# Last network of a fused four-layer model: one pipeline for routing, shared expert and sends, with fixed regions per expert

## The chip, the cores and the metric

The kernel runs on one core of a Trainium2 chip. The metric is the device time of one execution in microseconds. TensorE's clock is granted at one of two levels, 1.2 and 2.4 GHz; a granted clock of 0.50 in a row is the lower level throughout, 1.00 the upper.

## What is computed

Images and text become 32 x 324 tokens of 128 numbers. Two attention layers and two networks of experts follow, each added to its input. The change touches the last network (the first one, with 64 experts, stays as it is):

```
xn = layernorm(h)                                   # 32 x 324 tokens, 128 numbers each
wts, idx = top_k(xn @ gate_w.T, 1)                  # one of E = 8 experts per token
wts = softmax(wts)                                  # one value, so 1
y = w2[idx] @ (silu(w1[idx] @ xn) * (w3[idx] @ xn)) * wts      # I = 512
y = y + gelu(xn @ sw1.T) @ sw2.T                    # the shared expert, 512 wide
out = h + y
```

## The kernel before

The program is written engine by engine: each engine's list of instructions, with its waits on semaphores, is laid out by hand, unrolled, and nothing reorders it. A phase ends in a barrier. An image is 324 tokens, three tiles of R = 108 rows; `h` stays in SBUF. The phases that matter, in order of time:

- **Mixing**, `mix0` (line 2010). 41 pairs of tiles. POOL gathers rows of the first network's results by indirect DMA (line 2105), 208 of them at a pace of 5.3 per turn, and computes one reciprocal root per pair (line 2112). PE transposes (line 2128), ACT copies the result out (line 2157). In turn 1 POOL fills a tile of blanks (lines 2115 and 2116), and ACT, before its first turn, waits for it and stores it 23 times (line 2146) over the whole of `xs1`, the table from which the last network's experts read their tokens. A blank's token number is 2^20, which the final store drops.
- **Routing**, `route` (line 898), after the second attention. In turns of one image: DVE takes mean and variance (lines 1044, 1050), POOL the reciprocal root (lines 969, 972), DVE normalises (line 1037), PE transposes (line 1001), ACT copies (line 1018), PE multiplies by the gate (line 986), DVE takes maximum, index and mask (lines 1057 to 1077), and PE counts with two products (lines 994 and 995) how many tokens of each expert stand before each token. SP stores the normalised tokens and their transposes to HBM (lines 943, 945).
- **Lists**, `lists` (line 1104): DVE turns the counts into blocks of 128 tokens and the expert that owns each of the 92 blocks; SP stores that list and reads it back as one row (lines 1170, 1172).
- **Scatter**, `scatter` (line 1176): per image SP loads transposes, a slice of the experts' weights and the normalised tokens (lines 1222 to 1225); PE runs the shared expert's up (line 1265) and down products (line 1255) around ACT's Gelu (line 1285); DVE places each token (lines 1304 to 1318) and adds shared result and `h` into the row (line 1326); POOL sends the image's three tiles of rows, 260 numbers each, to their places in `xs1` by indirect DMA (line 1239). The experts' blocks lie one behind the other, so a place is known only when all tokens are counted.
- **Experts**, `experts` (line 1331): SP loads blocks at fixed addresses (line 1387), eight buffers ahead; PE reads the owner from the list; POOL stores each result row by token number (line 1489).

In `pads` (line 429), which another stage uses, SP reads an address from SBUF into a register before each store (line 438).

Of the kernel before, what the change touches and what calls it, by code (L numbers as in the profile page):

```python
# [31 lines left out]
D = 128  # L32
# [384 lines left out]
assert CAP >= max(GROUPS) * TOK + 128  # L417
BLOCKS = [-(-((n * TOK * 8 + 64 * 127) // 128) // 4) * 4 for n in GROUPS]
# [458 lines left out]
def ffn(nc, g, d, f):  # L877


    with Phase(nc, f"ffn{f.layer}") as own:  # L880
        r = Shared()
        r.top = own.sb("top", [R, NTILE, 8])
        r.expert = own.sb("expert", [R, NTILE, 8])
        r.pos = own.sb("pos", [R, NTILE, f.K], I32)
        r.counts = own.sb("counts", [128, TT, f.E])
        r.expert_row = own.sb("expert_row", [1, f.blocks], I32)
        r.w = own.sb("experts", [128, f.E * f.W])
        r.s_w = own.sem("experts_in")
        with Phase(nc, f"rank{f.layer}") as ranks:
            r.rank = ranks.sb("rank", [R, NTILE, f.E])  # L890
            r.iota = ranks.sb("iota", [R, f.E])
            route(nc, g, d, f, r)
            lists(nc, g, d, f, r)
            scatter(nc, g, d, f, r)
        experts(nc, g, d, f, r)


def route(nc, g, d, f, r):

    U = 4  # L900
    STAT, NORM, GATE, RANK = 0, 1, 2, 3
    E = f.E
    with Phase(nc, f"route{f.layer}") as ph:
        gate = ph.sb("gate", [D, E])
        before = ph.sb("before", [R, R], BF16)
        ones = ph.sb("ones", [R, 128], BF16)
        stats = [ph.sb(f"stats{j}", [R, TT, 6]) for j in range(U)]
# [3 lines left out]
        xn = [ph.sb(f"xn{j}", [R, TT, D]) for j in range(U)]  # L911
        xnT = [ph.sb(f"xnT{j}", [D, TOK]) for j in range(U)]
        logits = [ph.sb(f"logits{j}", [R, TT, E]) for j in range(U)]
        rep = ph.sb("replaced", [R, TT, E])
        top8 = [ph.sb(f"top8_{j}", [R, TT, 8]) for j in range(U)]
        where = ph.sb("where", [R, TT, 8], U32)
        mask = [ph.sb(f"mask{j}", [R, TT, E], BF16) for j in range(U)]
        total = ph.sb("gate_total", [R, NTILE])
# [3 lines left out]
        psC = ph.ps("psC", [128, 512])  # L922
        s_w, s_set = ph.sem("weights_in"), ph.sem("constants_set")
        s_stats, s_mv, s_veps, s_rstd, s_xn = (ph.sem(n) for n in ("stats", "mv", "veps", "rstd", "xn_written"))
        s_turned, s_xnT, s_gated, s_logits = (ph.sem(n) for n in ("turned", "xnT_written", "gated", "logits"))
        s_kept, s_first = ph.sem("top_kept"), ph.sem("first_taken")
        s_top, s_where, s_expert, s_rep, s_mask = (ph.sem(n) for n in ("top", "where", "expert", "replaced", "mask"))
        s_rankps, s_rank, s_count = ph.sem("rank_multiplied"), ph.sem("rank_written"), ph.sem("counts_added")
        s_exp, s_soft = ph.sem("gates_exp"), ph.sem("softmax_step")
        s_xn_out = [ph.sem(f"xn_out{j}") for j in range(U)]  # L930
        s_xnT_out = [ph.sem(f"xnT_out{j}") for j in range(U)]
        top_all = r.top[:, :, 0:f.K]

        with nc.Block() as block:
            @block.sync
            def _(sp):
                sp.dma_start(gate[:], d["gate" + str(f.layer)]).then_inc(s_w, 16)

                def body(m, j):
                    a = lagged(m, j, NORM, U)  # L940
                    if a:
                        wait(sp, s_xn, 3 * a.i + 3)
                        sp.dma_start(d["xf"][:, bass.ds(a.i * R, R), :].rearrange("t p e -> p t e"), xn[a.j][:]).then_inc(s_xn_out[a.j], 16)
                        wait(sp, s_xnT, a.i + 1)
                        sp.dma_start(d["xnT"][bass.ds(a.i, 1)].rearrange("o e t -> (o e) t"), xnT[a.j][:]).then_inc(s_xnT_out[a.j], 16)
                turns(sp, U, RANK, body)
                for j in range(U):
                    sp.wait_ge(s_xn_out[j], 16 * B // U)
                    sp.wait_ge(s_xnT_out[j], 16 * B // U)

            @block.gpsimd
            def _(pool):
                pool.memset(ones[:], 1.0).then_inc(s_set, 1)
                pool.memset(before[:], 1.0).then_inc(s_set, 1)
                pool.memset(r.counts[:], 0.0).then_inc(s_set, 1)
                pool.iota(r.iota[:], pattern=[[1, E]], base=0, channel_multiplier=0,
                          allow_small_or_imprecise_dtypes=True).then_inc(s_set, 1)
                pool.wait_ge(s_set, 4)
# [4 lines left out]
                def body(m, j):  # L963
                    a = lagged(m, j, STAT, U)
                    if a:
                        wait(pool, s_mv, 3 * a.i + 3)
                        wait(pool, s_rstd, a.i - 1)
                        stand(pool, g)
                        pool.tensor_scalar(veps[a.j][:], mv[a.j][:, :, 1], EPS, None, ALU.add).then_inc(s_veps, 1)
                        wait(pool, s_veps, a.i + 1)  # L970
                        wait(pool, s_xn, 3 * (a.i - 1))
                        pool.tensor_tensor(rstd[a.j][:], veps[a.j][:], g.minus_half[0:R, 0:TT], ALU.pow).then_inc(s_rstd, 1)
                turns(pool, U, RANK, body)

            @block.tensor
            def _(pe):
                pe.wait_ge(s_w, 16)
                pe.wait_ge(s_set, 5)

                def body(m, j):  # L980
                    a = lagged(m, j, GATE, U)
                    if a:
                        wait(pe, s_xnT, a.i + 1)
                        wait(pe, s_logits, a.i)
                        for t in range(TT):
                            mm = nc.tensor.matmul(psG[0:R, t * E:(t + 1) * E], xnT[a.j][:, t * R:(t + 1) * R], gate[:], start=True, stop=True)
                        mm.then_inc(s_gated, 1)
                    a = lagged(m, j, RANK, U)
                    if a:
                        wait(pe, s_mask, a.i + 1)  # L990
                        wait(pe, s_rank, a.i)
                        wait(pe, s_count, a.i)
                        mk = mask[a.j][:].rearrange("p t e -> p (t e)")
                        nc.tensor.matmul(psR[0:R, 0:TT * E], before[:], mk, start=True, stop=True)
                        nc.tensor.matmul(psC[:, 0:TT * E], ones[:], mk, start=True, stop=True).then_inc(s_rankps, 1)
                    a = lagged(m, j, NORM, U)
                    if a:
                        wait(pe, s_xn, 3 * a.i + 3)
                        wait(pe, s_xnT, a.i)
                        for t in range(TT):  # L1000
                            mm = nc.tensor.transpose(psT[:, t * R:(t + 1) * R], xn[a.j][:, t, :], g.ident[0:R, 0:R])
                        mm.then_inc(s_turned, 1)
                turns(pe, U, RANK, body)

            @block.scalar
            def _(act):
                def body(m, j):
                    a = lagged(m, j, GATE, U)
                    if a:
                        wait(act, s_gated, a.i + 1)  # L1010
                        wait(act, s_rep if f.K > 1 else s_where, 3 * (a.i - 1))
                        nc.scalar.copy(logits[a.j][:].rearrange("p t e -> p (t e)"), psG[0:R, 0:TT * E]).then_inc(s_logits, 1)
                    a = lagged(m, j, NORM, U)
                    if a:
                        wait(act, s_turned, a.i + 1)
                        wait(act, s_gated, a.i - 1)
                        wait(act, s_xnT_out[a.j], 16 * a.m)
                        nc.scalar.copy(xnT[a.j][:], psT[:, 0:TOK]).then_inc(s_xnT, 1)
                turns(act, U, RANK, body)
                act.wait_ge(s_soft, 1)  # L1020
                nc.scalar.activation(top_all, top_all, ACT.Exp).then_inc(s_exp, 1)

            @block.vector
            def _(dve):
                dve.wait_ge(s_set, 5)

                def tile1(t3, i, t):
                    return t3[:, bass.ds(i * TT + t, 1), :].rearrange("p o e -> p (o e)")

                def body(m, j):  # L1030
                    a = lagged(m, j, NORM, U)
                    if a:
                        wait(dve, s_rstd, a.i + 1)
                        wait(dve, s_turned, a.i - 1)
                        wait(dve, s_xn_out[a.j], 16 * a.m)
                        for t in range(TT):
                            nc.vector.tensor_scalar(xn[a.j][:, t, :], tile1(g.h, a.i, t), mv[a.j][:, t, 0:1], rstd[a.j][:, t:t + 1],
                                                    ALU.subtract, ALU.mult).then_inc(s_xn, 1)
                    a = lagged(m, j, STAT, U)
                    if a:  # L1040
# [1486 lines left out]
```

## Time and profile before

| | |
|---|---|
| median of 3 runs | 3237.22 us (3229.59 to 3241.77) |
| profiled execution | 3233.17 us, span 3231.4 us |
| instructions | 58513 |
| PE busy | 2629.7 us, 81% |
| DVE busy | 1977.3 us, 61% |
| POOL busy | 1703.5 us, 53% |
| ACT busy | 1247.2 us, 39% |

Busy shares are averages over stages with different limits; the stage's own rows say what bounds it. "Idle before" in a row, in square brackets, is the time for which that engine stood before the instruction, and the arrow says what ended it. PEld is PE's loading of weights, which overlaps its products. SPq and ACTq are those engines' issuing of DMAs.

### The profile page before, as it was taken

Reading aid. Unit: us, or ns where it says so; the run is one execution under the profiler, and the core shown is the slowest. Engines: PE = TensorE matmul, PEld = TensorE weight load, DVE = VectorE, ACT = ScalarE, POOL = GpSimd, SP = SyncE. Lnnn points to the kernel's source line nnn. Section 1 sums busy time; section 2 is a strip of 40 time slices with the busy share of each in tenths; the row PEclk is TensorE's granted clock in tenths of the full one; section 3 lists DMA queues with packets and bytes.
Section 4 is the critical chain, followed back from the end, with each engine's and each line's share of the span. In section 5 each row is a group of like instructions: output and inputs, shape, how many; then the busy total and the mean of one; then the engine's idle time right before and its main releaser. Section 6 shows DMA issues by size and latency. Waiting matters only on the chain. (4 is left out here: it accounts for less than half of the span.)

```text
span 3231.4 us, 58513 instructions
## 1 busy us (share of the span) xinstructions
PE 2629.7 (81%) x16150; PEld 1954.4 (60%) x16150; DVE 1977.3 (61%) x6572; ACT 1247.2 (39%) x2512; POOL 1703.5 (53%) x1872
## 2 busy tenths in 40 slices
PE   5868888888884499999999999366669865988998
PEld 5654555554452388899999988122239754665665
DVE  4766787878775145657887788355545584223554
ACT  1222555555553143344444444122235411322222
POOL 4760377777750577417775777578830032552332
PEclk9996887878776699999999999677779956998999
DMA  6876466677653967646665665633323323542221
GB/s 193 255 224 100 108 153 147 159 171 173 140 137 67 281 191 214 189 138 180 184 180 165 181 181 162 215 100 100 98 79 108 92 93 93 149 135 59 64 63 40
DMA packets 603621, 465.45 MB, mean 144 GB/s; under 512 B 120803, under 2 KB 560177, under 8 KB 602288
## 3 DMA queue, kind: packets, MB, share of 16 engines
q1 hardware_dynamic: 401320, 267.70, 31.7%
q0 software_dynamic: 51584, 101.15, 11.4%
q10 hardware_dynamic: 150408, 92.86, 9.9%
q8 instruction: 147, 2.41, 0.3%
q14 instruction: 162, 1.33, 0.1%
HBM read 245.73 MB, written 216.40 MB: 143 GB/s over the span
## 5 line engine op out<-in xcount | busy, mean ns | idle before, releaser
L1999 POOL DMA_INDIRECT weights_ring<-ys,ffn_pos x448 | 442.6, 988 | 257.9 <-issue 129.6
L595 POOL DMA_INDIRECT xs<-front_rows,front_rpos x448 | 434.3, 969 | 268.0 <-issue 135.7
L796 DVE TENSOR_REDUCE front_negmax<-front_psN 108x1 f32<-108x324 f32 x768 | 328.5, 484 | 154.3 <-PE front_psN L647 149.6
L1768 PE MATMUL exp_psH<-weights_experts,exp_xT 128*128 x1688 | 409.2, 386 | 4.8 <-DVE exp_hid L1935 2.6
L1768 PEld LDWEIGHTS exp_psH<-weights_experts,exp_xT 128*128 128x128 f32 x1688 | 309.3, 193 | 43.9 <-issue 8.8
L722 ACT ACTIVATE front_probs<-front_psS 108x972 f32<-108x972 f32 x256 | 250.9, 980 | 168.3 <-PE front_psS L625 162.2
L1935 DVE TENSOR_TENSOR exp_hid<-exp_hid,exp_psH 128x512 f32<-128x512 f32 x211 | 144.3, 684 | 225.4 <-ACT exp_hid L1820 222.5
L1986 POOL DMA_INDIRECT xs<-weights_ring,ffn_pos x208 | 203.4, 978 | 105.4 <-issue 65.9
L647 PE MATMUL front_psN<-front_k_stack,front_q_stack 96*108 96x324 bf16 x768 | 204.0, 369 | 66.4 <-DVE front_context L835 30.2
L2105 POOL DMA_INDIRECT mix_got<-ys,ffn_pos x208 | 204.3, 982 | 59.2 <-issue 57.6
L1784 PE MATMUL exp_psY<-weights_experts,exp_hidT 128*128 x1688 | 225.2, 276 | 2.1 <-DVE exp_hidT L1940 1.6
L625 PE MATMUL front_psS<-front_q_stack,front_k_stack 98*108 98x324 bf16 x768 | 186.2, 360 | 32.2 <-ACT front_probs L722 23.8
L1784 PEld LDWEIGHTS exp_psY<-weights_experts,exp_hidT 128*128 128x128 f32 x1688 | 206.4, 193 | 4.5 <-issue 4.3
L1489 POOL DMA_INDIRECT out_h<-exp_y,exp_to x92 | 89.3, 971 | 221.8 <-DVE exp_y L1479 215.7
L647 PEld LDWEIGHTS front_psN<-front_k_stack,front_q_stack 96*108 96x108 bf16 x768 | 105.9, 150 | 161.8 <-issue 61.4
L1820 ACT ACTIVATE exp_hid<-exp_psH 128x512 f32<-128x512 f32 x211 | 126.2, 598 | 186.9 <-PE exp_psH L1768 186.4
L1815 ACT COPY exp_xT<-exp_psX 128x512 f32<-128x512 f32 x211 | 123.7, 586 | 191.3 <-PE exp_psX L1753 73.6
L1753 PE MATMUL exp_psX<-ident,exp_x 128*128 128x128 f32 x844 | 129.5, 277 | 77.7 <-DMA exp_x<-xs 57.7
L1826 ACT COPY exp_y<-exp_psY 128x512 f32<-128x512 f32 x211 | 123.8, 587 | 149.7 <-PE exp_psY L1784 145.8
L1422 PE MATMUL exp_psH<-ffn_experts,exp_xT 128*128 x368 | 175.3, 599 | 0.0
L1977 DVE SCALAR_TENSOR_TENSOR ffn_h<-weights_ring,ffn_gates,ffn_h 128x128 f32<-128x128 f32 (+1 forms) x448 | 157.8, 352 | 25.9 <-DMA weights_ring<-ys,ffn_pos 14.0
L612 PE MATMUL front_psO<-front_probs,front_v 108*32 108x324 f32 x1536 | 167.1, 585 | 0.3 <-ACT front_probs L722 0.3
(296 smaller groups left out, 5505.3 us busy)
## 6 DMA issues: line engine op xcount, KB each, us to landing
exp_x<-xs SPq DMA_DIRECT2D x844, 64.0 KB
ys<-exp_y ACTq DMA_DIRECT2D x211, 256.0 KB
emb_patches<-in_patches SPq DMA_DIRECT2D x32, 588.0 KB, 6.2
front_q_stack<-q_scratch SPq DMA_DIRECT2D x192, 81.0 KB
front_k_stack<-k_scratch SPq DMA_DIRECT2D x192, 81.0 KB
weights_experts<-in_exp ACTq DMA_DIRECT2D x8, 1536.0 KB, 8.2
xs<-mix_blank ACTq DMA_DIRECT2D x23, 520.0 KB, 6.9
exp_x<-xs SPq DMA_DIRECT2D x92, 130.0 KB
```

The lines of the kernel that those rows point to most:

```text
L595: pool.indirect_dma_start(d["xs0"][tile.group], bass.IndirectOffsetOnAxis(ap=rpos[j][0:tile.rows, k:k + 1], axis=0), rows[j][0:tile.rows, ...
L612: mm = nc.tensor.matmul(psO[32 * r:32 * r + 32, 0:TOK], vone[a % U][:, c, 4 * half + r, :], probs[half][:, r, c, :], start=(c == 0), stop= ...
L625: mm = nc.tensor.matmul(psS[0:R, c, 0:TOK], k_st[mixi % U][:, k, c * R:(c + 1) * R], q_st[mixi % U][:, k, :], start=True, stop=True)
L647: nc.tensor.matmul(psN[0:R, t, 0:TOK], q_st[score % U][0:SK, k, t * R:(t + 1) * R], k_st[score % U][0:SK, k, :], start=True, stop=True).th ...
L722: nc.scalar.activation(probs[k // 4][:, k % 4], psS[0:R, :, 0:TOK], ACT.Exp, scale=0.25).then_inc(s_exp, 1)
L796: nc.vector.tensor_reduce(negmax[score % 2][:, t, k:k + 1], psN[0:R, t, 0:TOK], AX.X, ALU.max, negate=True).then_inc(s_max, 1)
L1422: mm = nc.tensor.matmul(psH[n][:, k, :], xT[n][:], w[:, bass.ds(at[0] + k * I, I)], start=True, stop=True)
L1768: mm = nc.tensor.matmul(psH[a % 2][:, b // 2, (b % 2) * 2 * I:(b % 2 + 1) * 2 * I], xT[a % 2][:, b * 128:(b + 1) * 128], w[:, bass.ds(at[b ...
L1784: mm = nc.tensor.matmul(psY[:, b * D:(b + 1) * D], hidT[a % 2][:, b * 128:(b + 1) * 128], w[:, bass.ds(at[b] + 2 * I, D)], start=True, sto ...
L1986: pool.indirect_dma_start(d["xs0"][NG - 1], bass.IndirectOffsetOnAxis(ap=r.pos[0:tile.rows, tile.n, k:k + 1], axis=0), r.ring[0:tile.rows, ...
L1999: pool.indirect_dma_start(got[u % S][0:tile.rows, k, :], None, d["ys0"][t], bass.IndirectOffsetOnAxis(ap=r.pos[0:tile.rows, tile.n, k:k + ...
L2105: pool.indirect_dma_start(got[u % S][0:tile.rows, k, :], None, d["ys0"][NG - 1], bass.IndirectOffsetOnAxis(ap=r.pos[0:tile.rows, tile.n, k ...
```

## The change

`scatter` goes, and `route` takes its work in. Each expert gets a fixed region of `CAP1` = 32 x 324 + 128 rows in `xs1`, so a token's place is known as soon as the images before it are counted. The new loop has 37 turns. In turn n, image n has its statistics taken (STAT), image n-1 is normalised and transposed (NORM), n-2 multiplied by the gate and by the shared expert's first matrix (GATE), n-3 ranked, placed and multiplied by the second matrix (RANK), n-4 added up (READ), n-5 sent (SEND). ACT normalises instead of DVE, straight into the row that is sent, in seven buffers. On DVE a reduction, comparisons and a table of numbers replace maximum and index; the gate's value is computed by POOL's second power. Nothing of the normalised tokens is stored. Three PSUM buffers take the up products, two the down products.

The blank rows go, in `mix0` too: after all sends, `lists` writes 128 rows of pads behind each expert's last token, at addresses that SP reads from SBUF, and one dead block of pads stands behind the last region. The list has a second row, the address of each block, which SP reads into a register before each of the experts' loads.

```diff
-        with Phase(nc, f"rank{f.layer}") as ranks:
-            r.rank = ranks.sb("rank", [R, NTILE, f.E])
-            r.iota = ranks.sb("iota", [R, f.E])
-            route(nc, g, d, f, r)
-            lists(nc, g, d, f, r)
-            scatter(nc, g, d, f, r)
+        route(nc, g, d, f, r)
+        lists(nc, g, d, f, r)
         experts(nc, g, d, f, r)
...
-    STAT, NORM, GATE, RANK = 0, 1, 2, 3
+    STAT, NORM, GATE, RANK, READ, SEND = range(6)
+    TURNS = B + SEND
...
 def _(sp):
+    share = f.E * f.W // B
+    for i in range(B):
+        wait(sp, s_xnT, i)
+        sp.dma_start(r.w[:, i * share:(i + 1) * share], d["exp" + str(f.layer)][:, i * share:(i + 1) * share]).then_inc(r.s_w, 16)
+    sp.dma_start(xs[E * CAP1:E * CAP1 + 128, :], r.pad[:]).then_inc(s_dead, 16)
+    sp.wait_ge(s_dead, 16)
...
 def _(pool):
+    for n in range(TURNS):
+        a = of(n, SEND)
+        if a is not None:
+            pool.wait_ge(s_h, a + 1)
+            pool.wait_ge(s_gate, a + 1)
+            pool.wait_ge(s_id, a + 1)
+            pool.wait_ge(s_pos, a + 1)
+            for t in range(TT):
...
+        a = of(n, STAT)
+        if a is not None:
+            pool.wait_ge(s_mv, TT * (a + 1))
...
+            pool.tensor_tensor(rstd[a % U][:], veps[a % U][:], g.minus_half[0:R, 0:TT], ALU.pow).then_inc(s_rstd, 1)
+        a = of(n, GATE)
+        if a is not None:
+            pool.wait_ge(s_over, a + 1)
++                        pool.tensor_tensor(soft[a % U][:], euler[:], over[a % U][:], ALU.pow).then_inc(s_soft, 1)
...
 def _(pe):
+    def up(a, c):
...
+    def down(a, t):
...
+    for n in range(TURNS):
+        norm, a, pick = of(n, NORM), of(n, GATE), of(n, RANK)
+        if a is not None:
+            pe.wait_ge(s_xnT, a + 1)
+            wait(pe, s_logits, a)
...
+                mm = nc.tensor.matmul(psG[0:R, t * E:(t + 1) * E], xnT[a % U][:, t * R:(t + 1) * R], gate[:], start=True, stop=True)
...
+        if pick is not None:
+            pe.wait_ge(s_mask, pick + 1)
...
+            nc.tensor.matmul(total, ones[:], mk, start=True, stop=True).then_inc(s_rankps, 1)
+        if a is not None:
...
+            for c in range(3):
+                up(a, c)
+        if pick is not None:
+            pe.wait_ge(s_hid, NC * pick + NC)
+            wait(pe, s_h, pick - 1)
+            down(pick, 0)
+        if a is not None:
+            up(a, 3)
+        if pick is not None:
+            down(pick, 1)
+        if norm is not None:
+            pe.wait_ge(s_xn, TT * (norm + 1))
+            wait(pe, s_xnT, norm)
...
+                mm = nc.tensor.transpose(psT[:, t * R:(t + 1) * R], rows[norm % V][:, t, 0:D], g.ident[0:R, 0:R])
+        if pick is not None:
+            down(pick, 2)
...
 def _(act):
+    for n in range(TURNS):
+        norm, a = of(n, NORM), of(n, GATE)
+        if a is not None:
+            act.wait_ge(s_gated, a + 1)
...
+            nc.scalar.copy(logits[a % U][:].rearrange("p t e -> p (t e)"), psG[0:R, 0:TT * E]).then_inc(s_logits, 1)
+        for c in range(NC):
+            if a is not None:
+                hidden(a, c)
+            if norm is not None and c < TT:
+                if c == 0:
+                    act.wait_ge(s_shift, norm + 1)
+                    act.wait_ge(s_rstd, norm + 1)
+                    wait(act, s_sent[norm % V], 16 * TT * (norm // V))
+                    nc.scalar.copy(rows[norm % V][:, :, 2 * D:2 * D + 1], ids[:, norm * TT:(norm + 1) * TT].unsqueeze(2)).then_inc(s_id, 1)
+                nc.scalar.activation(rows[norm % V][:, c, 0:D], g.h[:, norm * TT + c, :], ACT.Identity, bias=shift[norm % U][:, c:c + 1],
+                                     scale=rstd[norm % U][:, c:c + 1]).then_inc(s_xn, 1)
+        if norm is not None:
+            act.wait_ge(s_turned, norm + 1)
...
+            nc.scalar.copy(xnT[norm % U][:], psT[:, 0:TOK]).then_inc(s_xnT, 1)
...
 def _(dve):
+    for n in range(TURNS):
...
+            dve.wait_ge(s_rankps, a + 1)
...
+                nc.vector.tensor_tensor(now[:, t + 1, :] if t < TT - 1 else then[:, 0, :], now[:, t, :], total[:, t * E:(t + 1) * E],
...
+            dve.wait_ge(s_soft, a + 1)
...
+            dve.wait_ge(s_down, a + 1)
...
+            dve.wait_ge(s_logits, a + 1)
...
 def _(sp):
+    for kind in range(2):
+        sp.dma_start(d["owner"][kind].unsqueeze(1), entry_i[0:N, kind:kind + 1]).then_inc(s_out, 16)
+    for lo in range(0, E, 4):
+        _, starts = nc.values_load_multi_w_load_instructions(
+            begin[0:1, lo:lo + 4], engines=[mybir.EngineType.SP], min_val=0, max_val=E * CAP1 - 128,
...
+        for at in starts:
+            sp.dma_start(d["xs" + str(f.layer)][bass.ds(at, 128), :], r.pad[:]).then_inc(s_padded, 16)
+    sp.wait_ge(s_out, 32)
+    sp.dma_start(r.list[:].rearrange("o (k n) -> o k n", n=N), d["owner"].unsqueeze(0)).then_inc(s_in, 16)
     sp.wait_ge(s_in, 16)
...
-def scatter(nc, g, d, f, r):
...
-            sp.dma_start(x[a.j][:], xs[a.i * 128:(a.i + 1) * 128, :]).then_inc(s_x[a.j], 16)
+            _, at = nc.values_load_multi_w_load_instructions(
+                r.list[0:1, f.blocks + a.i:f.blocks + a.i + 1], engines=[mybir.EngineType.SP],
...
+            sp.dma_start(x[a.j][:], xs[bass.ds(at[0], 128), :]).then_inc(s_x[a.j], 16)
...
-        if n == 1:
-            pool.memset(blank[:, :, 0:2 * D], 0.0).then_inc(s_blank, 1)
-            pool.memset(blank[:, :, 2 * D:], 2.0 ** 20).then_inc(s_blank, 1)
...
-    act.wait_ge(s_blank, 2)
-    for lo in range(0, FFN1.rows, 512):
-        act.dma_start(d["xs1"][lo:lo + 512, :].rearrange("(p m) e -> p (m e)", p=128), blank[:].rearrange("p m e -> p (m e)")).then_inc(s_blanked, 16)
...
-    act.wait_ge(s_blanked, 16 * (FFN1.rows // 512))
...
-    d["xnT"] = dram("xnT_scratch", (B, D, TOK))
-    d["xf"] = dram("xn_flat", (TT, B * R, D))
-    d["xs1"] = dram("xs1", (FFN1.rows, WIDE))
+    d["xs1"] = dram("xs1", (FFN1.E * CAP1 + 128, WIDE))
```

## Rows read from the trace of the kernel before

**Rows 1.** Stretches; columns: length, busy PE, PEld, DVE, ACT, POOL (instructions), PEclk, DMA share, GB/s
```profile
2571.90:2698.00 126.10, 73.75 (x352) 57.97 (x352) 101.95 (x741) 19.84 (x65) 36.37 (x69) 0.50 0.27 85
...
2711.50:2910.00 198.50, 171.36 (x1024) 125.11 (x1024) 50.24 (x320) 57.76 (x129) 95.04 (x101) 0.97 0.50 143
...
2921.00:3231.00 310.00, 294.49 (x1564) 199.19 (x1564) 148.13 (x368) 80.56 (x185) 89.30 (x92) 0.97 0.20 58
```

**Rows 2.** Timeline of one image in the routing stage, around 2640 us
```profile
2637.64 0.80 PE L1001 MATMUL route_psT<-ident,route_xn 108*128 108x108 f32 x3 [0.43 <-DVE route_xn L1037]
...
2638.48 0.43 ACT L1018 COPY route_xnT<-route_psT 128x324 f32<-128x324 f32 x1 [1.99 <-PE route_psT L1001]
...
2638.96 1.25 PE L986 MATMUL route_psG<-route_gate,route_xnT 128*108 128x8 f32 x6 [0.52 <-ACT route_xnT L1018]
...
2639.99 0.18 DVE L1083 TENSOR_TENSOR rank_rank<-route_psR,ffn_counts 108x24 f32<-108x24 f32 x1
...
2641.09 0.67 DVE L1044 BATCH_NORM_STATS2 route_stats<-h 108x6 f32<-108x128 f32 x3
```

**Rows 3.** Timeline of one image in the scatter stage, around 2805 us
```profile
2802.98 2.67 PEld L1255 LDWEIGHTS scat_psY<-scat_shared_out,scat_hid 128*108 128x108 f32 x24 [1.04 <-ACT scat_hid L1285]
...
2806.44 0.99 ACT L1285 ACTIVATE scat_hid<-scat_psA 128x324 f32<-128x324 f32 x2 [3.51 <-PE scat_psA L1265]
...
2808.66 0.98 POOL L1239 DMA_INDIRECT xs<-scat_rows,ffn_pos  x1 [0.30 <-issue]
```

**Rows 4.** The tile of the rows that are sent, over the whole trace
```profile
L1239 POOL DMA_INDIRECT xs<-scat_rows,ffn_pos x96: 982/986/1133, 2725.7 to 2909.2; - x96
...
L1326 DVE TENSOR_TENSOR scat_rows<-scat_psY,h x32: 556/558/559, 2724.2 to 2905.1; 108x384 f32<-108x384 f32 x32
```

**Rows 5.** Timeline across the end of the scatter stage into the experts
```profile
2909.17 0.98 POOL L1239 DMA_INDIRECT xs<-scat_rows,ffn_pos  x1 [0.30 <-issue]
2920.80 26.77 SPq L1387 DMA_DIRECT2D exp_x<-xs  x13
...
2936.75 1.88 PE L1422 MATMUL exp_psH<-ffn_experts,exp_xT 128*128 x4
```

**Rows 6.** Timeline across the lists between routing and scatter
```profile
2698.17 0.14 POOL L1123 IOTA lists_block_no<- 128x1 f32 x1 [10.47 <-ACTq L1120]
...
2702.35 0.25 SPq L1170 DMA_DIRECT2D owner_scratch<-lists_owner_i  x1
2707.90 0.22 SPq L1172 DMA_DIRECT2D ffn_expert_row<-owner_scratch  x1
...
2711.53 1.77 SPq L1211 DMA_DIRECT2D scat_shared_out<-in_sw  x4
```

**Rows 7.** Timelines of the first turns of the mixing stage
```profile
2054.25 0.97 POOL L2115 MEMSET mix_blank<- 128x1024 f32 x1
...
2055.30 21.25 ACTq L2146 DMA_DIRECT2D xs<-mix_blank  x17
...
2084.81 0.37 ACT L2157 COPY mix_nxT<-mix_psT 128x256 f32<-128x256 f32 x1 [48.09 <-issue]
...
2093.81 1.04 POOL L2112 TENSOR_TENSOR mix_rstd<-mix_veps,minus_half 128x4 f32<-128x4 f32 x1 [16.34 <-DVE mix_veps L2207]
```

**Rows 8.** Waits in the mixing stage, 2044 to 2393 us
```profile
POOL mix_rstd L2112 <- DVE mix_veps L2207: 25.4, 3, 16.3
```

**Rows 9.** The tile of the routing stage's rstd
```profile
L972 POOL TENSOR_TENSOR route_rstd<-route_veps,minus_half x32: 878/879/888, 2574.6 to 2686.8; 108x3 f32<-108x3 f32 x32
```

**Rows 10.** Groups by line and form: the normalising activation of the mixing stage
```profile
L2161 ACT ACTIVATE mix_hx<-ffn_h,mix_bias,mix_scale 128x128 f32<-128x128 f32 x82 | 35.8, 483 | 0.0
```

**Rows 11.** Timeline of the start of the routing stage
```profile
2572.88 0.68 DVE L1044 BATCH_NORM_STATS2 route_stats<-h 108x6 f32<-108x128 f32 x3 [1.70 <-POOL route_before L960]
...
2575.48 0.86 DVE L1037 TENSOR_SCALAR route_xn<-h,route_mv,route_rstd 108x128 f32<-108x128 f32 x3 [1.46 <-POOL route_rstd L972]
```

**Rows 12.** Timeline of SP in the front stage: pads from register addresses
```profile
700.49 4.33 SPq L438 DMA_DIRECT2D xs<-zero  x8
```

More of the change, by code:

```diff
@@ L960, in _ @@
+                pool.memset(r.pad[:, 2 * D:], 2.0 ** 20).then_inc(s_set, 1)
+                for j in range(V):
+                    pool.memset(rows[j][:, :, 2 * D:], 0.0).then_inc(s_set, 1)
+                pool.wait_ge(s_set, 9 + V)
                 pool.affine_select(out=before[:], in_=before[:], compare_op=ALU.is_ge, fill=0.0, base=-1,
                                    pattern=[[1, R]], channel_multiplier=-1).then_inc(s_set, 1)
[L963 to L972, printed above, removed]
@@ L975, in _ @@
+                for j in range(V):
+                    pool.wait_ge(s_sent[j], 16 * TT * len(range(j, B, V)))
             @block.tensor
             def _(pe):
+                pe.wait_ge(s_set, SETS)
                 pe.wait_ge(s_w, 16)
[L978 to L984, printed above, removed]
+                def up(a, c):
+                    q = NC * a + c
+                    wait(pe, s_hid, q - 2)
+                    nc.tensor.matmul(psA[q % 3][0:f.shared[c], 0:TOK], w_in[:, LO[c]:LO[c] + f.shared[c]], xnT[a % U][:],
+                                     start=True, stop=True).then_inc(s_in, 1)
@@ L1019, in _, with hidden @@
-                turns(act, U, RANK, body)
-                act.wait_ge(s_soft, 1)
-                nc.scalar.activation(top_all, top_all, ACT.Exp).then_inc(s_exp, 1)
+                act.wait_ge(s_set, SETS)
+                def hidden(a, c):
+                    q = NC * a + c
+                    act.wait_ge(s_in, q + 1)
+                    wait(act, s_down, a - 1)
+                    nc.scalar.activation(hid[a % U][0:f.shared[c], c, :], psA[q % 3][0:f.shared[c], 0:TOK], f.act_shared).then_inc(s_hid, 1)
@@ L1143, in _ @@
                 step(nc.vector.tensor_scalar(nblk[:], nblk[:], 1.0, None, ALU.max))
+                step(nc.vector.tensor_scalar(skip[:], nblk[:], -128.0, float(CAP1), ALU.mult, ALU.add))
                 step(nc.vector.tensor_copy(run[0][:, pad:], nblk[:]))
@@ new lines, in _ @@
+                for kind in range(2):
[3 more added lines that the diff above has]
+                        begin[0:1, lo:lo + 4], engines=[mybir.EngineType.SP], min_val=0, max_val=E * CAP1 - 128,
+                        skip_runtime_bounds_check_because="a count from zero on top of the expert's first row")
+                    for at in starts:
+                        sp.dma_start(d["xs" + str(f.layer)][bass.ds(at, 128), :], r.pad[:]).then_inc(s_padded, 16)
```

459 lines of the change are left out of this document (153 added, 306 removed).

## Prediction

> **What bounds the kernel now.** The median of the three runs is 3237.22 us; the profiled execution took 3233.17 us with a span of 3231.4, so 1.8 us lie around the span. I make the sum against 3233.17, which is 0.13% under the median.
>
> I first cut the trace into stretches, because the busy shares of the whole span mix stages with different limits. Three stretches are touched after the attention [rows 1]: routing takes 126.1 us at a granted clock of 0.50 (1.2 GHz) with DVE busy for 102; the shared expert with the sends takes 198.5 us at 0.97 (2.4 GHz) with PE busy for 171; the experts, 310 us, have PE busy for 294. So one stage is bound by DVE while PE is slow and four tenths idle, the next by PE while DVE is idle three quarters of the time: the two have complementary engines.
>
> Within a stage I read one image. In routing its PE instructions are three transposes of 0.80 and six gate instructions of 1.25 [rows 2]. In the next stage 24 weight loads pace the down products in 2.67 us, PE then stands until ACT has the hidden values [rows 3], and an image comes every (2905.1 - 2724.2) / 31 = 5.84 us [rows 4]. POOL's three sends start 0.98 + 0.30 = 1.28 us apart [rows 3], 3.8 us per image, and wait for DVE in between. From the last send to the first load of the experts 10.6 us pass [rows 5]; the lists between the two stages take 2698.17 to 2711.53 = 13.4 us, 5.5 of them one small store that is read back [rows 6].
>
> One more place is touched, far earlier. At the start of the mixing stage ACT issues 23 stores of blank rows before any of its own work, and its first copy comes at 2084.8, after 48 us; POOL, which issues gathers, stands for 16.34 us because of it [rows 7]. All its waits of that kind in the stage sum to 25.4 us in three pieces [rows 8], so between the start and the tail POOL never stops: it bounds the stage, and time taken off its start moves everything behind it.
>
> **The change, part by part.** *Mixing stage.* The stores and their two memsets go. ACT can answer the first transposes at once, so POOL's 16.34 us go, and 0.97 us of memset with them: **-17.2 us**. Nothing after the start hides it, since POOL does the same gathers in any case. Bounds: 0, if another wait fills the hole, and -18.
>
> *One pipeline per image.* The period P of a turn is the largest of four engine sums, all per image.
> PE: the gate and the transposes at 2.4 GHz cost half of their rows at 1.2 GHz, 0.63 and 0.40 [rows 2]; two rank products are priced like two of the gate's six instructions, 0.21; the down products cost 2.67 [rows 3]; the up products are eight instructions, and four with 512 columns take 1.88 us with the last one's tail [rows 5], so about 0.43 each and 0.27 with 324 columns, together 2.2. Sum 6.1.
> POOL: three sends 3.8, one added power for the gate value beside the one for rstd, 0.88 each [rows 9], the small addition and semaphores 0.35: sum 5.9. Its sends stand ahead of the next image's rstd; DVE's shift and ACT's normalisation wait for that, but a turn later.
> ACT: four activations at 0.55 (a pair takes 0.99 [rows 3], and a semaphore), three normalisations at about 0.44 start to start (0.48 each, overlapped [rows 10]), the copy of 0.43 [rows 2], two small copies 0.4: sum 4.4.
> DVE: some sixteen small operations at 0.18 to 0.22 with their semaphores [rows 2], statistics 0.67 [rows 2], their aggregation about half of that, the sum of 0.56 [rows 4]: about 5.
> So PE sets the turn, POOL close behind. PE's own order covers ACT: the last product group of 0.87 us (a third of 2.67) stands between the transposes and the next gate, while ACT needs 0.43 and two semaphores for its copy. I add 0.3 us for the groups where PE has to pass a wait: **P = 6.4**, with bounds 5.9 (POOL alone, everything covered) and 7.5 (a chain like the present one, where 5.84 stands for PE work of 4.9).
>
> *From the stage's start to the experts' first load*, now 2571.9 to 2920.8 = 348.9 us [rows 1, 5]. Set-up: DVE starts 1.0 us in [rows 11]; seventeen constants instead of five hold all engines, +1.1 (estimate, bounds 0.5 and 3). Filling: turn 0 is 2.6 us (statistics to normalisation [rows 11]); turn 1, normalisation 1.5, transposes 0.8, copy 0.43 and semaphores, 3.4; turn 2, at 1.2 GHz with a first gate and four up products, 6.5. Together 14.6. Then 31 turns at 6.4 are 198.4. Behind them POOL still has three images of sends, 3 x 3.8 = 11.5. The 10.6 us from the last send to the next stage [rows 5] stay, now ahead of the lists; I take that gap as the price of leaving a stage whose last work is POOL's sends; the lists stay at 13.4 [rows 6] with as many DVE steps. SP gets a second small store and eight pad stores from register addresses; eight such cost 4.33 us of issue [rows 12], beside the 5.5 us for which the list's round trip waits, but the read-back is queued behind 1 MB of pads: +2 (bounds 0, if covered, and +6). The experts' first load waits for one register load more, +0.5; later ones are issued eight blocks ahead of PE, which bounds the stage.
> Sum: 14.6 + 198.4 + 11.5 + 10.6 + 15.4 + 0.5 = 251.0, against 348.9: **-97.9 us**.
>
> *At nothing:* 64 stores and 64 loads of normalised tokens leave SP and the DMA queues, hidden now under engine work at a DMA share of 0.27 and 0.50 [rows 1]. Only the first loads' latency at the scatter stage's start was visible, and that stretch is inside the 348.9. SP keeps the weight slices, one per image, with most of a turn to spare.
>
> Total: 3233.2 - 17.2 - 97.9 = **3118 us**.
>
> **The rivals.** *A: POOL becomes the bound, 0.14.* POOL must do two powers and three sends in each turn while DVE is busy nearly throughout. If it is held up by DVE, five of whose small operations (0.18 us each) have both inputs in SBUF, its sum is 5.9 + 0.9 = 6.8 and P about 6.9 to 7.3; 31 x 0.5 to 0.9 later: 3133 to 3146. Against it: the power takes 878 to 888 ns in all 32 cases [rows 9], with DVE busy beside it. By the Trainium skill (SBUF — State Buffer, Who interferes with whom) a VectorE instruction with two SBUF inputs and a GpSimd instruction that reads SBUF exclude each other, and the later one waits. By that rule POOL's sum would be 6.8; this trace's narrow spread doesn't show it.
>
> *B: the mixing stage gives its gain back, 0.09.* If gathers arrive no faster because POOL runs into the four buffers, the 17.2 us stay: 3135. Against it: in the steady part it doesn't wait [rows 8].
>
> *C: the merge doesn't overlap, 0.04.* A wait closes a loop across turns (say the rank product at the head of PE's turn, for DVE's mask, with all products queued behind it), and each turn takes what the two stages take now, 126.1 / 32 + 5.84 = 9.8: 31 x 3.4 more, 3223, which can't be told from no change. The two depths of buffer and the order on each engine, read side by side, show no such loop.
>
> *D: slower, 0.03.* The granted clock stays at its lower level, as it does now in the stage with the gate and the transposes [rows 1]. There PE is busy for 58% of the time. At 1.2 GHz PE's 6.1 us become 12: 31 x 5.8 more, 3298. It decides where the stalls are so many that the clock falls in every turn; P must pass about 10.1 for the whole to be slower. Against it: at 171 of 198.5 us busy the clock is 0.97 [rows 1], and the new turn is fuller. The Trainium skill (TensorE: Matmul & The Clock Gate, Part 1) has the throttled state as the default, released by sustained activity; by that rule the denser turn is granted 2.4 GHz, and the trace agrees with both stages.
>
> **How the numbers follow.** The forecast has 0.70: 3118, its own range 3100 (P = 5.9, which takes off 15, and small gains) to 3135 (P = 6.9). A and B lie up to 3146 and, together, 3160; so 3100 to 3160 leaves out C, D and a little at either end. A measurement of this kernel tells about 0.5% (16 us) from no change: forecast, A and B are faster by more, 0.93; C is the same, 0.04; D is slower, 0.03.
>
> **What would show it.** In the profile of the changed kernel: no idle time of POOL's rstd in the first turns of mixing; a steady distance of 6.4 us between the sums that fill the rows, with a clock of 0.95 or more over the stage; PE busy above 90% there and its largest idle before the transposes or the gate; 10 us between the last send and the first list step; experts unchanged at 310. Wrong would be: POOL without a gap in every turn at a period of 6.8 or more (A), a mixing stage that ends when it does now (B), two engines waiting for each other in turn at a period above 9 (C), a clock of 0.5 to 0.8 (D).

## The result, and the profile after

The changed kernel takes 3095.82 us (median of 4 runs, 3091.45 to 3106.65) against 3234.31 (4 runs, 3229.59 to 3241.77): a ratio of 0.9583, 95% interval 0.9559 to 0.9608. The sign of the forecast held, and so did its account of the mixing stage; the engine that sets the new turn was not the one that it named. 3095.8 lies 22 us under the predicted 3118 and just outside the range of 3100 to 3160.

Its profiled execution was its longest run (3106.65 us, span 3104.9). In that one, by stretch (us; each ends where the next begins):

| stretch | before | predicted | after |
|---|---|---|---|
| to POOL's first power in mixing | 2053.2 | same | 2055.3 |
| mixing, first to last power | 326.1 | 308.9 | 306.8 |
| to routing's start | 192.6 | same | 192.7 |
| routing's start to the experts' first load | 348.9 | 251.0 | 239.2 |
| experts | 310.6 | 310 | 310.9 |

So the stretch that was to take 251 us took 239, mixing 2 us less than predicted, and the front, the same code in both, was 2 us late. The changed kernel's stages, with columns and stretches as in [rows 1] (routing with the sends cut into filling, steady part and tail; then the lists and the experts):

```profile
2554.80:2575.00 20.20, 12.89 (x72) 10.08 (x73) 7.25 (x47) 9.93 (x27) 7.82 (x27) 0.75 0.19 57
2575.00:2750.00 175.00, 174.47 (x1278) 151.59 (x1278) 107.74 (x676) 99.93 (x295) 144.73 (x172) 1.00 0.31 90
2750.00:2774.30 24.30, 3.13 (x30) 2.92 (x28) 2.64 (x14) 0.00 (x0) 10.65 (x12) 0.65 0.17 51
2774.30:2794.00 19.70, 0.00 (x0) 0.00 (x0) 3.32 (x21) 0.00 (x0) 0.09 (x1) 0.50 0.59 55
2794.00:3104.90 310.90, 294.60 (x1564) 199.28 (x1564) 148.21 (x368) 80.43 (x185) 89.30 (x92) 0.97 0.21 58
```

In the steady part the granted clock is 1.00 (2.4 GHz) where routing had 0.50, and PE counts as busy throughout. But PE is not what sets the turn. POOL's timeline of one turn there (the last bracket is the idle time before the row):

```profile
2692.04 0.26 POOL L995 TENSOR_SCALAR route_veps<-route_mv 108x3 f32<-108x3 f32 x1
2692.38 0.89 POOL L999 TENSOR_TENSOR route_rstd<-route_veps,minus_half 108x3 f32<-108x3 f32 x1
2693.25 0.84 POOL L1004 TENSOR_TENSOR route_soft<-route_euler,route_over 108x3 f32<-108x3 f32 x1
2694.32 1.10 POOL L989 DMA_INDIRECT xs<-route_rows,route_pos  x1 [0.22 <-issue]
2695.72 0.99 POOL L989 DMA_INDIRECT xs<-route_rows,route_pos  x1 [0.31 <-issue]
2697.02 0.99 POOL L989 DMA_INDIRECT xs<-route_rows,route_pos  x1 [0.30 <-issue]
2698.04 0.26 POOL L995 TENSOR_SCALAR route_veps<-route_mv 108x3 f32<-108x3 f32 x1
```

In this turn POOL waits for nobody: 6.00 us from one small addition to the next, filled by one addition, two powers and three sends with their issue. Others wait for POOL; DVE does so 2.0 us in each turn (waits between 2600 and 2740 us: total, times, longest):

```profile
DVE route_shift L1107 <- POOL route_rstd L999: 44.6, 23, 2.0
```

The 31 distances between the sums that fill the rows are 5.75 six times, then 5.99 on average over 22, and 4.36, 4.70 and 1.29 at the end, where there are no new images. In mixing POOL's wait for DVE [rows 8] is down to one piece, at the tail:

```profile
POOL mix_rstd L2027 <- DVE mix_veps L2115: 8.1, 1, 8.1
```

Behind the sends come the gap [rows 5] and the lists [rows 6]:

```profile
2774.24 0.14 POOL L1190 IOTA lists_block_no<- 128x1 f32 x1 [10.96 <-ACTq L1187]
...
2778.41 0.66 SPq L1232 DMA_DIRECT2D owner_scratch<-lists_entry_i  x2
2779.87 4.43 SPq L1238 DMA_DIRECT2D xs<-ffn_pad  x8
2786.47 0.28 SPq L1240 DMA_DIRECT2D ffn_list<-owner_scratch  x1
2793.98 3.63 SPq L1304 DMA_DIRECT2D exp_x<-xs  x5
```

The timelines leave out what stands in an engine's queue without keeping it busy. By line, the trace shows most of the gap: at the end of the sending stage POOL's queue has a DRAIN, an instruction for which the stage's barrier waits (its length in ns and its start in us, before and after):

```profile
L1206 POOLq DRAIN  x1: 7882/7882/7882, 2912.2 to 2912.2; - x1
```
```profile
L950 POOLq DRAIN  x1: 7891/7891/7891, 2765.4 to 2765.4; - x1
```

In the changed kernel POOL's last send ends at 2763.3, and POOL's wait for the landing of its sends 1.8 us later; then come 7.9 us of DRAIN, to 2773.3, and 0.9 us of barrier and clearing of semaphores.

### The profile page after: what moved, and what is told of

It is laid out like the page before. It is cut to its first block and busy times, and to the rows that moved or that the text cites. A ratio compares the mean times of both kernels' runs of the same rounds, so it can differ in the third digit from the quotient of the medians.

```text
span 3104.9 us, 58524 instructions
## 1 busy us (share of the span) xinstructions
PE 2567.7 (83%) x16150; PEld 1930.6 (62%) x16150; DVE 1943.9 (63%) x6247; ACT 1278.2 (41%) x2639; POOL 1731.6 (56%) x1909
## 5 line engine op out<-in xcount | busy, mean ns | idle before, releaser
L724 ACT ACTIVATE front_probs<-front_psS 108x972 f32<-108x972 f32 x256 | 250.7, 979 | 167.6 <-PE front_psS L627 162.4
```

Of the source, the lines that this page charges most:

```text
L724: nc.scalar.activation(probs[k // 4][:, k % 4], psS[0:R, :, 0:TOK], ACT.Exp, scale=0.25).then_inc(s_exp, 1)
```

## The experiments

All start from the changed kernel, the later ones from the run named in their text. "The stretch" is from routing's start to the experts' first load, 239.2 us in the changed kernel.

**Blank rows back.** The removed lines of the mixing stage:

```
+ pool.memset(blank[:, :, 0:2 * D], 0.0); pool.memset(blank[:, :, 2 * D:], 2.0 ** 20)   # at n == 1
+ act.wait_ge(s_blank, 2)
+ for lo in range(0, FFN1.rows, 512):
+     act.dma_start(d["xs1"][lo:lo + 512, :]..., blank[:]...).then_inc(s_blanked, 16)
```

> The changed kernel with the 23 stores of blank rows and their two memsets put back at the start of the mixing stage, nothing else; the rows are overwritten or never read. Theory 1 (the prediction's): ACT stands in the issue of the stores for 48 us, POOL's first rstd waits for it, and as POOL bounds the stage all of it reaches the end: idle time of POOL's rstd of 16 us at the start again, the stage (first gather to last power) 336 us long instead of 316.4, the whole 17 to 20 us longer than the changed kernel, 3113 to 3116. Rival: the stage became shorter for another reason (fewer bytes on the DMA queues in all of it, or a different place in the memory), then the stage stays at 317 to 325 us.

Measured: 3120.14 us (4 runs), ratio to before 0.9661 (0.9634 to 0.9687), above the expected 3113 to 3116. The three waits are there again, and mixing takes 326.2 us, what it took before:

```profile
POOL mix_rstd L2029 <- DVE mix_veps L2124: 27.0, 3, 16.3
...
L2029 POOL TENSOR_TENSOR mix_rstd<-mix_veps,minus_half x41: 1000/1044/1073, 2047.6 to 2373.8; 128x4 f32<-128x4 f32 x41
```

The ten profiles of this study without the stores have 305.5 to 308.8, 307.6 on average, so the stores cost **18.6 us**, and the rival falls. The stretch was 4.4 us longer here; TensorE's granted clock averaged 0.52 in its first 20.4 us, against 0.75 in the ten profiles of the other kernels with the new loop. Why the clock rose later in this one is open.

**POOL's sum made shorter and longer.**

```
- pool.tensor_tensor(soft[a % U][:], euler[:], over[a % U][:], ALU.pow).then_inc(s_soft, 1)   # no gate power
+ pool.memset(soft[j][:], 1.0)                                                            # once, for both buffers
```
```
+ pool.tensor_tensor(again[:, a * TT:(a + 1) * TT], euler[:], over[a % U][:], ALU.pow)      # two gate powers
```

> The changed kernel with POOL's second power of each turn (the gate value, e to the power zero) replaced by a constant 1.0 written once; DVE keeps its reciprocal and product. Theory 1 (POOL's own queue sets the turn: its rows in one turn sum to 5.97 us without a gap at a period of 6.00, and PE follows close behind): POOL's sum falls to 5.1, the period falls to what PE needs, 5.75 us as in the first full turns before the sends begin, 31 x 0.25 = 8 us off, 3088. Theory 2 (the prediction's: PE's sum sets the turn, and was 6.0 instead of 6.4): the period stays at 6.00, the time at 3096, and POOL gets 0.85 us of idle time in each turn.

> The changed kernel with POOL's gate power done twice in each turn, the first time into a tile that nobody reads. Theory 1 (POOL sets the turn): the whole power is added, period 6.00 + 0.85 = 6.85, 32 x 0.85 = 27 us more, 3123, and PE gets waits of about 1 us in each turn. Theory 2 (PE sets the turn and POOL has room, at most 0.1 to 0.3 by its rows): period 6.55 to 6.75, 18 to 24 us more. If DVE kept POOL from SBUF (the prediction's rival A), the rows of the power would be longer than 0.89 us in some turns.

**PE's sum made longer.**

```
+ if c == 0:
+     nc.tensor.matmul(psA[q % 3]..., w_in[...], xnT[a % U][:], start=True, stop=True)      # ahead of the same product
```

> The changed kernel with the first up product of each image done twice (the same values into the same bank, two instructions of 0.285 us start to start, 0.57 us of PE in each turn). Theory 1 (POOL sets the turn and PE has 0.25 us of room): period 5.75 + 0.57 = 6.32, 31 x 0.32 = 10 us more, 3106, and POOL gets 0.3 us of idle time in each turn. Theory 2 (PE sets the turn): period 6.57, 18 us more, 3114. If PE had much more room than the trace shows, nothing would change.

| kernel | turn, us | the stretch, us | who has idle time in each turn |
|---|---|---|---|
| changed | 6.00 | 239.2 | DVE, 2.0 for POOL's rstd |
| no gate power | 5.75 | 232.8 | POOL, 0.57 |
| two gate powers | 6.83 | 264.3 | PE, 0.8 for ACT's rows |
| one more product on PE | 6.29 | 250.7 | POOL, 0.28 |

Waits of the last three in 2600 to 2730 us, one row from each in this order:

```profile
POOL route_veps L997 <- ACT route_rows L1088: 13.8, 23, 0.6
```
```profile
PE route_psT L1061 <- ACT route_rows L1093: 15.1, 20, 0.8
```
```profile
POOL route_veps L995 <- DVE route_mv L1151: 6.4, 19, 0.6
```

The whole times with two powers and with more PE work, one run each, are 3122.26 and 3115.97 us. By itself 3115.97 would fit theory 2's 3114 better than theory 1's 3106, but a single run can't tell them apart where the front alone moves by 11 us (below); the turn of 6.29 (not 6.57) and the 11.5 us more in the stretch (not 18) do. So theory 1 holds in all three. Without one power the turn is PE's (5.75, in every turn), and POOL waits; with one more, all 0.83 us of it reach the turn; PE had 6.00 - 5.75 = 0.25 us of room, so that 0.54 us more of PE cost 0.29. The turn is the larger of POOL's 6.00 and PE's 5.75. The whole time of the run without the gate power, 3098.45 us (4 runs, ratio 0.9596, 0.9561 to 0.963), can't be told from the changed kernel's; the 6 us stand in the stretch alone.

**Pads ahead of the table.**

```
- sp.wait_ge(s_step, g.list_steps1)
+ sp.wait_ge(s_step, 1)
  ...                                   # the eight pad stores
+ sp.wait_ge(s_step, g.list_steps1)     # and then the table's two stores
```

> The changed kernel with one thing turned round in the lists: SP issues the eight pad stores as soon as DVE's first list step has the addresses, and the two stores of the block table behind them, instead of ahead of them. Theory 1: the lists take 19.7 us instead of the predicted 15.4 because the last pad lands about 9 us after its issue, and its issue waits for 4 us of list steps that it doesn't need; the stretch from the first list step to the experts' first load falls from 19.7 to about 15.3 us. Rival: the table's round trip through memory ends the stretch, then it stays at 19 to 21 us, since the table's stores now start 1.5 us later.

From the first list step at 2769.7 to the first load are 17.8 us, not 15.3 and not 19 to 21:

```profile
2770.59 4.39 SPq L1236 DMA_DIRECT2D xs<-ffn_pad  x8
2775.04 0.77 SPq L1239 DMA_DIRECT2D owner_scratch<-lists_entry_i  x2
2782.67 0.21 SPq L1241 DMA_DIRECT2D ffn_list<-owner_scratch  x1
2787.54 2.04 SPq L1305 DMA_DIRECT2D exp_x<-xs  x3
```

One run took 3100.58 us. In the changed kernel the pads did end the lists: SP's last wait is for them. They land late there because they stand behind the table's two stores; a pad takes 8.9 us from issue to landing (the median of eight, last column), and ahead of the stores 2.1. The lines are SP's wait, then the pads in the changed kernel and with pads first:

```profile
SPq L1242 <- DMA xs<-ffn_pad: 5.6, 1, 5.6
```
```profile
xs<-ffn_pad SPq DMA_DIRECT2D x8, 130.0 KB, 8.9
```
```profile
xs<-ffn_pad SPq DMA_DIRECT2D x8, 130.0 KB, 2.1
```

Only 1.9 us came off, since the table's round trip ends the lists now: 7.6 us from two stores of 0.4 KB to the read-back (8.1 in the changed kernel).

**Lists inside routing, and this with the gate value written once.** The lists' steps and SP's part move behind the last turn of the routing stage (pads first); the stage of their own goes. The second kernel also drops POOL's power and DVE's three small operations for the gate value:

```
- lists(nc, g, d, f, r)
+ rows[j][:, :, 2 * D:] set to 1.0 once, in place of soft, recip, over and their products
```

> The changed kernel with the work of the lists (the steps on DVE, the pads, the table's round trip on SP, pads first) at the end of the routing stage instead of in a stage of its own. DVE has its last image 9 us before POOL's last send ends, and from there to the first list step 11 us pass without work on any engine. Theory 1: that gap belongs to the end of POOL's sends and needs no engine, so that the whole list work fits beside the tail and the gap; the experts' first load comes 11 to 12 us after the last send instead of 30.7 us, 19 us off, 3077. Rival 1: the 1 MB of pads competes with the last sends and holds up their landing, then the gap grows and 8 to 14 us come off, 3082 to 3088. Rival 2: the gap is a price of every stage change and is paid behind SP's last work, then about 7 us come off, 3089.

> The kernel of the run with the lists inside routing, and the gate value of 1.0 written once into the rows' buffers instead of POOL's power and DVE's subtraction, reciprocal and product in each turn (with one expert per token the weight is e to the zero over itself). Theory 1 (period 5.75 by PE, as in the run without the gate power, where 6.1 us came off the stretch from routing's start to the lists): 19 and 6 add up, 3071. Rival: the shorter DVE turn lets PE run ahead into another wait, and only the 19 us of the lists are left, 3077.

> The changed kernel once more, as it is, on the chip of the runs above. Theory: the 15 us between its own runs (3091.5 to 3106.7) lie ahead of the change, in the stages that both kernels share: mixing's first power of POOL came at 2055.3 us in its profiled execution and at 2044.3 to 2048.8 in four others with the same code ahead of it, while mixing (306.8 to 307.8 us from first to last power) and the experts (310.3 to 311.7) differ by 1 us. So 3096 within 5 us, and the stretch from routing's start to the experts' first load 239 us within 2. Rival: the spread lies in the new stage, then that stretch differs by 5 us or more from 239.2.

Measured: the lists inside routing 3085.84 us (4 runs; ratio 0.9555, 0.9521 to 0.9589), the stretch 226.2, 13 us less instead of 19; both 3081.99 (6 runs; 0.9534, 0.9512 to 0.9556), the stretch 221.9; the changed kernel again 3102.26 (6 runs, 3096.91 to 3107.25; 0.9595, 0.9572 to 0.9618), the stretch 238.8. This last median misses the expected 3096 within 5, but its stretch came as expected, so the spread of the runs is not in the new stage: POOL's first power of mixing came at 2044.3 to 2055.3 us over eleven profiles with the same code ahead of it.

The lists inside routing came out in the range of rival 1, and by a late landing of the sends, as rival 1 has it (though not by the pads, as the table on the chip shows below). SP reads the table back 10.1 us after its stores; POOL's last send ends at 2756.3, and its wait for the landing 7.4 us later, where the changed kernel needs 1.8. In the run with both these are 10.9 and 10.5 us; the last three lines are of the queues, by line:

```profile
2744.54 4.54 SPq L977 DMA_DIRECT2D xs<-ffn_pad  x8
...
2748.94 0.99 POOL L1010 DMA_INDIRECT xs<-route_rows,route_pos  x1 [0.30 <-issue]
2749.13 0.72 SPq L980 DMA_DIRECT2D owner_scratch<-route_entry_i  x2
2760.06 0.21 SPq L982 DMA_DIRECT2D ffn_list<-owner_scratch  x1
2770.58 4.49 SPq L1269 DMA_DIRECT2D exp_x<-xs  x6
```
```profile
L1022 POOLq EVENT_SEMAPHORE  x3: 43/43/16198, 2744.2 to 2760.5; - x3
L957 POOLq DRAIN  x1: 7891/7891/7891, 2760.8 to 2760.8; - x1
L957 SPq DRAIN  x1: 7/7/7, 2762.0 to 2762.0; - x1
```

The last send is out at 2749.9. POOL's wait for the sends (the one of 16.2 us from 2744.2 on) ends at 2760.4, and only then does its DRAIN begin, which lasts to 2768.7. SP has reached its own end of the stage at 2762.0, so POOL is last. The saving of the power did add up to the last send's end (208.6 us from routing's start with the lists inside routing, 201.2 with both); 3.1 us of it were lost behind the sends.

**The table on the chip.** The comparison of 92 blocks with 8 experts is done on one partition (`[1, 92, 8]` per step) straight into the list; the two stores and the read-back go. In a second kernel SP clears the stage's semaphores at its end instead of POOL.

> The kernel of the run with both, and the block table worked out on one partition of DVE straight into the list (92 x 8 values per step), so that its two stores to memory and the read-back go; SP has only the pads left, whose bytes landed at 2752 us there. In that run the experts' first load came 20.6 us after POOL's last send, 10.5 us after the read-back was issued. Theory 1: the stretch without work is paid behind whichever engine is last, and SP's round trip was; the first load then comes 11 to 12 us after the last send, as in the kernel before (10.6) and the changed kernel (11.0 to the lists), 9 us off the run with both, 3073. Rival: a gap of 8 to 10 us is paid behind the barrier of the stage in any case, and something else than the round trip holds SP: then less than 4 us come off.

> As the run with the table on the chip, but at the end of the routing stage SP instead of POOL clears the stage's semaphores. If the 8 to 9 us without work between the landing of POOL's last sends and the next stage are POOL's (its way from the end of its sends to the clearing of the semaphores), the first load comes 2 to 4 us after the last send's landing, 7 us earlier than in the run beside it; if POOL must arrive late at the barrier anyway, or the gap belongs to the landing of the sends, nothing changes (within 1 us from last send to first load).

Measured: 3076.01 us (5 runs, 3074.47 to 3078.73), ratio 0.951 (0.9496 to 0.9524), **the fastest kernel of this study**; the stretch 213.9, and 11.4 us from the last send's end to the first load. The number is theory 1's, its reason is not: SP's round trip was not last in the run with both. Without the table's stores POOL's wait for its sends ends 1.8 us after the last of them again, though the same eight pads are stored beside them. So the late landing goes with the table's two small stores and not with the pads; why stores of 4 bytes per partition should hold up others is not shown.

With SP clearing (one run, 3079.84 us) it is 11.6: nothing changes. The clearing was never the long part: POOL's DRAIN, 7.89 us here too, stands ahead of it. In all twelve profiles this DRAIN takes 7.88 to 7.89 us and begins when the sends have landed, 1.8 us or 10.5 us after the last one. What POOL does in it stays open.

## Why the prediction was right or wrong

**Mixing: right.** -17.2 predicted, -18.6 measured by the run with blank rows back (-19.3 between the two profiles of the table). Most of the missing 1.4 us is in POOL's other waits [rows 8]: 25.4 - 8.1 = 17.3 went and not only the first 16.34, and 0.97 of memset with it, 18.3 together. Rival B (the gain given back) fell.

**The period: the step that failed.** "So PE sets the turn, POOL close behind ... I add 0.3 us for the groups where PE has to pass a wait: P = 6.4." Both halves are wrong in this step. PE's turn is 5.75 without a stall, as PE's timeline in the run without the gate power shows by its start times (its second column holds modelled durations, tail included):

```profile
2694.94 0.65 PE L1031 MATMUL route_psG<-route_gate,route_xnT 128*108 128x8 f32 x6
2695.45 0.20 PE L1038 MATMUL route_psR<-route_mask,route_before 108*108 108x24 bf16 x1
2695.50 0.17 PE L1039 MATMUL route_psR<-route_mask,route_ones 108*128 108x24 bf16 x1
2695.52 1.88 PE L1014 MATMUL route_psA<-route_xnT,route_shared_in 128*128 128x324 f32 x6
2697.24 1.04 PE L1020 MATMUL route_psY<-route_shared_out,route_hid 128*108 128x128 f32 x8
2698.11 0.71 PE L1014 MATMUL route_psA<-route_xnT,route_shared_in 128*128 128x324 f32 x2
2698.66 1.04 PE L1020 MATMUL route_psY<-route_shared_out,route_hid 128*108 128x128 f32 x8
2699.53 0.44 PE L1056 MATMUL route_psT<-ident,route_rows 108*128 108x108 f32 x3
2699.82 1.04 PE L1020 MATMUL route_psY<-route_shared_out,route_hid 128*108 128x128 f32 x8
2700.69 0.65 PE L1031 MATMUL route_psG<-route_gate,route_xnT 128*108 128x8 f32 x6
```

From start to start: gate 0.51, rank products 0.07, up products 1.72 + 0.55, down products 3 x 0.87, transposes 0.29. The forecast had 0.63 + 0.21 + 2.2 + 2.67 + 0.40 = 6.1, because it took several terms from durations at 1.2 GHz halved, in which the last instruction's tail is counted for each group, while on a busy PE the next group starts under that tail: rank products (priced like the gate's) 0.14 too much, gate 0.12, transposes 0.11, down products 0.06, and the up products 0.07 too little. The 0.3 us for waits had no row behind it, and the order on PE covered them all. POOL's sum was predicted at 5.9 and came at 5.97; it was the bound, and the time is the lower bound that the forecast named ("5.9, POOL alone, everything covered"). With these two sizes the rule "the largest of four engine sums" gives 6.00, so the rule was right and PE's sum was mis-sized: 31 x 0.4 = **12.4 us**, where the whole stretch came out 11.8 lower. The sign that the prediction named for its own account, PE busy above 90%, came true all the same (174.5 of 175 us): with modelled durations it doesn't tell a PE that sets the turn from one with 0.25 us of room.

**The other terms of the stretch.** Filling to turn 3: 14.6 predicted, 13.6 measured (2554.8 to the gate at 2568.4). Turns and tail together 198.4 + 11.5 = 209.9 predicted, 194.9 measured: 12.4 by the period, 1.5 by six turns at 5.75, the rest in the tail. Gap behind the sends 10.6 predicted, 11.0 measured: right in size, and in its account ("the price of leaving a stage whose last work is POOL's sends"), of which the DRAIN is the larger part. Lists with the first load: 15.9 predicted, 19.7 measured, inside the bound (+6 at most). The term named the right mechanism, a wait behind 1 MB of pads, but took 2 us near the covered end; the pads stand behind the table's stores and land 8.9 us after their issue. That these 3.8 us hide a quarter of the 15 us of turns and tail is luck.

**At nothing: right.** Experts 310.9, and no wait for the removed stores and loads.

**The rest of the miss** is the base. The profiled execution, which the sum has to be held against, took 3106.65, 11.4 us under 3118. The median is 10.8 lower still: that execution's front was the latest of eleven, 6.2 us over their average of 2049.1; the other runs left no profile, so the remaining 4.6 have no place. The changed kernel's two medians, 3095.8 and 3102.3, lie on either side of the range's lower end. The range held the unknown costs of the change, but no room for the front, which moved by 11 us from one execution to another; its lower end already needed P = 5.9.

**Rivals.** A had its sign right and its price wrong: POOL without a gap in every turn did come, but at 6.00, not 6.9 to 7.3. The powers kept their length with DVE busy beside them (878 to 891 ns over 32 turns). The mechanism it rested on does exist, and the table on the chip shows it where DVE's steps are long:

```profile
2748.73 0.91 DVE L1195 TENSOR_TENSOR route_below<-route_block_no,route_run 1x736 f32<-1x736 f32 x1
2748.89 1.62 POOL L1004 DMA_INDIRECT xs<-route_rows,route_pos  x1 [0.30 <-issue]
2749.68 0.91 DVE L1196 TENSOR_REDUCE route_entry<-route_below 1x92 f32<-1x736 f32 x1
2750.62 0.91 DVE L1197 TENSOR_TENSOR route_below<-route_below,route_skip 1x736 f32<-1x736 f32 x1
2750.81 1.59 POOL L1004 DMA_INDIRECT xs<-route_rows,route_pos  x1 [0.30 <-issue]
2751.56 0.91 DVE L1198 TENSOR_REDUCE route_start<-route_below 1x92 f32<-1x736 f32 x1
...
2752.70 0.98 POOL L1004 DMA_INDIRECT xs<-route_rows,route_pos  x1 [0.30 <-issue]
```

Two sends, each begun beside a DVE step of 0.91 us with two inputs in SBUF, took 1.62 and 1.59 us (1.61 and 1.58 in the run with SP clearing); the third, beside short steps, 0.98. By the Trainium skill (SBUF — State Buffer, Who interferes with whom) such a DVE instruction excludes a GpSimd instruction that reads SBUF; these rows agree, if the send, which takes its positions from SBUF, counts as one. In the changed kernel, where DVE's steps of that kind take 0.18 us, no send is longer than 1.13 us. C and D fell: no loop across turns, and a clock of 1.00 in the steady part.

## What to carry to other kernels

Size an engine's turn by start-to-start times from a stretch in which it is busy without a break, and add nothing for waits that the engine's order covers; then the largest sum is the period, and two sums within 5% of each other should both be carried. An engine with few, long instructions (here POOL with two powers and three sends) is easily the bound of a merged stage, and an operation taken from it pays only down to the next engine: 0.85 us less gave 0.25. When two runs are a part of a per cent apart, compare the stretch that the change touches, not the whole: here the shared front moved by 11 us over eleven profiles, and the stretch by 0.4 between two profiles of one kernel. Where all engines stand, ask for the queues' own rows by line before calling the gap a latency: here it was an instruction.

## What the runs showed of the hardware

- Two stores of 0.4 KB (92 partitions x 4 bytes) to memory and their read-back: 5.5 us for one alone [rows 6], 8.1 for two with eight pad stores issued behind them, 7.6 behind the pads, 10.1 and 10.9 behind pads and beside sends. Stores issued just behind or beside these small ones land late: pads 8.9 us after their issue (2.1 ahead of them), POOL's sends 7.4 and 10.5 us after the last one's end (1.8 without). The same table worked out on one partition costs four DVE steps of 0.91 us.
- From the end of POOL's last send to the next stage 10.6 to 11.6 us pass in four kernels: 1.8 us to the landing, a DRAIN of POOL's queue of 7.88 to 7.89 us (in all twelve profiles), then barrier and clearing. At the end of the experts, where POOL stores rows by indirect DMA too, it is 7.57 us, before and after. What it does is open.
